# Moving the third layer norm of a decoder layer from GpSimd to ScalarE, and finishing its mean earlier

### What is the reference?

```python
x = _layernorm(x + attn(x, bv_q, bv_k, bv_v))            # 4 heads of 512, sigmoid scores, causal
x = _layernorm(x + xattn(x, ctx, ctx, Wq, Wk, Wv, Wo, bo, g))   # linear attention over the channels
x = _layernorm(x + ffn(x, router_w, A, B))               # top 2 of 4 experts of rank 16

def xattn(q, k, v, Wq, Wk, Wv, Wo, bo, g):               # 8 heads of 64, 256 channels, n = 2048
    qh, kh, vh = (project(w, a) for w, a in ((Wq, q), (Wk, k), (Wv, v)))
    qh = softmax(qh, axis=-2) * 64 ** -0.5
    kh = softmax(kh, axis=-1)
    context = einsum('bhdn,bhen->bhde', kh, vh)
    out = einsum('bhde,bhdn->bhen', context, qh)         # then Wo, bo, and a norm over the channels
```

### What was edited?

The third norm is applied by ScalarE (an activation with scale and shift, one for each tile of 2048 columns) in place of GpSimd (a tensor_scalar for each tile). In ScalarE's order it stands behind the exponentials of the third head (`h` = 2) and ahead of that head's last two key copies. VectorE finishes the mean of the third norm behind the key sum of the third head, and no longer ahead of the first norm's `ln_finish`. In `rest`, behind the last round, the norm moves to ScalarE too. A semaphore that nothing waited for is gone.

```diff
--- before.py
+++ after.py
@@ -228,7 +228,7 @@
         gated_ready = sem("gated_ready")
         gated_hi, gate_norm = sem("gated_hi"), sem("gate_norm")
         gate_order = sem("gate_order")
-        x2_normed, x3_begun = sem("x2_normed"), sem("x3_begun")
+        x2_normed = sem("x2_normed")
 
 
         RAW = [("c", 0), ("c", 1), ("c", 2), ("c", 3), ("ct", 0), ("ct", 1), ("ct", 2), ("ct", 3)]
@@ -688,6 +688,13 @@
                 act.wait_ge(*freed(i, "mt", h, 2))
                 activation(m_part[:, h, HI, :], msum, ACT.Copy).then_inc(m_hi, 1)
 
+            def x3_norm(i):
+
+                act.wait_ge(ln_nmr[2], i)
+                for t in range(CT_):
+                    activation(x2[:, t, :], x2[:, t, :], ACT.Identity, bias=nmr[:, 2, t:t + 1],
+                               scale=rstd[:, 2, t:t + 1]).then_inc(ln_done[2], 1)
+
             def mid_copies(i):
                 act.wait_ge(*full(i, "mid"))
                 activation(midt[0:ARW, :], bank("mid")[0:ARW, 0:T],
@@ -829,6 +836,8 @@
                 et_hi_parts(i, 2, 0)
                 et_hi_parts(i, 2, 1)
                 exp_keys(i, 2, [3])
+                if ffn:
+                    x3_norm(i)
                 et_hi_parts(i, 2, 2)
                 exp_keys(i, 3, [0])
                 et_hi_parts(i, 2, 3)
@@ -941,13 +951,6 @@
                 v = e_buf[:, (n % 4) * 512:(n % 4 + 1) * 512].rearrange("p (h d) -> p h d", h=LH)
                 tt(v, v, qrden[:, n % 2, :].unsqueeze(2).to_broadcast([P, LH, LD]),
                    ALU.mult).then_inc(q_norm, 1)
-
-            def x3_norm(i, t):
-                if t == 0:
-                    pool.wait_ge(ln_nmr[2], i)
-                    pool.sem_inc(x3_begun, 1)
-                nc.gpsimd.tensor_scalar(x2[:, t, :], x2[:, t, :], rstd[:, 2, t:t + 1], nmr[:, 2, t:t + 1],
-                                        ALU.mult, ALU.add).then_inc(ln_done[2], 1)
 
             def linear(i, nxt):
                 ahead = {6: lambda: c_split_lo(nxt, 0, [0]), 7: lambda: c_split_lo(nxt, 0, [1]),
@@ -978,11 +981,7 @@
                 if ffn:
                     root(i - 1, 2)
                 root(i, 0)
-                if ffn:
-                    x3_norm(i, 0)
                 x1_split_lo(i, 0)
-                if ffn:
-                    x3_norm(i, 1)
                 x1_split_lo(i, 1)
                 q_normed(i, 0)
                 q_normed(i, 1)
@@ -1402,6 +1399,8 @@
                 et_lo_parts(i, 2, 0)
                 et_lo_parts(i, 2, 1)
                 key_sum(i, 2)
+                if ffn:
+                    ln_finish(i - 1, 2)
                 residual(i, 3)
                 key_min(i, 3, 0)
                 residual_stats(i, 3)
@@ -1410,8 +1409,6 @@
                 ln_prepare(i, 0)
                 key_min(i, 3, 1)
                 et_lo_parts(i, 2, 2)
-                if ffn:
-                    ln_finish(i - 1, 2)
                 ln_finish(i, 0)
                 for c in range(CH):
                     for t in range(CT_):
```

### What does the profiler show before the change?

How to read it: one execution, slowest core, us unless ns; L and a number is a source line. 1 busy time by engine, 2 the same in 40 slices (tenths; PEclk the granted TensorE clock), 3 DMA queues, 4 the chain that set the end, 5 groups by cost and what they waited for, 6 DMA issues and landing times.

```text
span 2736.6 us, 50448 instructions
## 1 busy us (share of the span) xinstructions
PE 2478.8 (91%) x15298; PEld 2125.1 (78%) x15298; DVE 2139.2 (78%) x4444; ACT 1463.3 (53%) x4802; POOL 1093.3 (40%) x864
## 2 busy tenths in 40 slices
PE   4999989989998999989999899998998999899995
PEld 3887877878777787877878778787787877778784
DVE  6687877877788787877878778777787778878775
ACT  2473744727356373653737547374472735637363
POOL 4251532525345162442615425153352534516241
PEclk8999999999999999999999999999999999999998
DMA  5020221202112110121202212021120211211000
GB/s 195 32 81 14 86 70 63 86 27 84 53 63 88 67 63 33 63 93 63 78 17 86 70 63 86 11 87 67 63 86 29 84 51 63 88 67 64 31 32 32
DMA packets 51404, 176.33 MB, mean 64 GB/s; under 512 B 5024, under 2 KB 5152, under 8 KB 46752
## 3 DMA queue, kind: packets, MB, share of 16 engines
q1 hardware_dynamic: 51104, 172.70, 17.5%
HBM read 139.13 MB, written 33.55 MB: 63 GB/s over the span
## 4 chain that ended last, share of the span: by engine, by line
PE 61%; DVE 18%; ACT 12%; issue 8%; POOL 1%; DMA 0%; DVEq 0%; ACTq 0%; SPq 0%; POOLq 0%
PE bank L351 14%; PE bank L353 13%; PE bank L352 13%; PE bank L373 6%; PE bank L362 3%; ACT e_buf L733 3%; PE bank L395 2%; PE bank L486 2%; PE bank L512 2%; DVE xa L1161 2%; PE bank L542 2%; DVE t_part L1111 1%; ACT ybuf L773 1%; DVE e_buf L1238 1%; ACT e_buf L661 1%
## 5 line engine op out<-in xcount | busy, mean ns | idle before, releaser
L351 PE MATMUL bank<-ct_part,t_part 128*128 128x256 f32 x1024 | 324.9, 317 | 102.5 <-DVE t_part L1111 102.5
L733 ACT ACTIVATE e_buf<-bank,qmin 128x64 f32<-128x64 f32 x1024 | 311.7, 333 | 172.3 <-DVE e_buf L1238 172.2
L351 PE MATMUL bank<-m_part,t_part 128*128 128x256 f32 x1024 | 313.4, 306 | 32.3 <-DVE t_part L1286 31.6
L942 POOL TENSOR_TENSOR e_buf<-e_buf,qrden 128x512 f32<-128x512 f32 x256 | 270.4, 1059 | 127.2 <-DVE qrden L1253 120.1
L353 PE MATMUL bank<-ct_part,t_part 128*128 128x256 f32 x1024 | 305.2, 298 | 0.0
L352 PE MATMUL bank<-ct_part,t_part 128*128 128x256 f32 x1024 | 305.0, 298 | 0.0
L351 PEld LDWEIGHTS bank<-ct_part,t_part 128*128 128x128 f32 x1024 | 210.5, 206 | 112.6 <-DVE t_part L1111 100.1
L353 PE MATMUL bank<-m_part,t_part 128*128 128x256 f32 x1024 | 289.1, 282 | 0.0
L352 PE MATMUL bank<-m_part,t_part 128*128 128x256 f32 x1024 | 288.9, 282 | 0.0
L672 ACT ACTIVATE t_part<-bank 128x512 fp32r<-128x512 f32 x256 | 149.8, 598 | 257.1 <-PE bank L353 227.7
L927 POOL TENSOR_TENSOR xv<-xa,vb 128x512 f32<-128x512 f32 x128 | 165.7, 1310 | 289.4 <-PE bank L373 277.8
(11 more groups left out here) (149 smaller groups left out, 7452.2 us busy)
## 6 DMA issues: line engine op xcount, KB each, us to landing
xt_buf<-in_xt SPq DMA_DIRECT2D x64, 512.0 KB, 5.1
raw<-in_ctx SPq DMA_DIRECT2D x64, 512.0 KB, 5.9
xa<-in_x SPq DMA_DIRECT2D x64, 512.0 KB, 4.1
raw<-in_ctxt SPq DMA_DIRECT2D x64, 512.0 KB, 3.3
out<-x SPq DMA_DIRECT2D x32, 1024.0 KB, 4.0
vb<-in_bv_v SPq DMA_DIRECT2D x1, 1024.0 KB, 7.5
x<-in_bt SPq DMA_DIRECT2D x1, 1024.0 KB, 8.9
x<-in_art SPq DMA_DIRECT2D x1, 544.0 KB, 7.8
```

The source lines that it names most:

```text
L351: mm(dst, stat(HI), mov(HI), start=first, stop=False)
L733: one = activation(e_buf[:, o + h * LD:o + (h + 1) * LD], bank("q", s)[:, h * LD:(h + 1) * LD], ACT.Exp, bias=qmin[:, s % 2, h:h + 1], sca ...
L942: tt(v, v, qrden[:, n % 2, :].unsqueeze(2).to_broadcast([P, LH, LD]), ALU.mult).then_inc(q_norm, 1)
```

### What were the times without the change?

| | us |
|---|---|
| median of three runs | 2740.32 (2739.36 to 2741.2) |
| the profiled execution | 2738.28, span 2736.6 |
| TensorE matmul busy | 2478.8 (91%) |
| VectorE busy | 2139.2 (78%) |
| ScalarE busy | 1463.3 (53%) |
| GpSimd busy | 1093.3 (40%) |

### What did the forecast say?

Most of a round was taken as TensorE-bound, but waiting for VectorE where the change acts. Savings of 1.2, 1.6 and 1.2 us made 4.0 us in each of 15 rounds, 60 us: 2680 us, between 2655 and 2708.

### Faster or slower?

Run time went down by 2.3%.

The changed kernel takes 2677.24 us (median; 2676.83 to 2678.14) against 2739.84 us before, run beside it: ratio 0.9772, 95% interval 0.9755 to 0.9789, so 62.6 us less. The profiled execution of after took 2676.88 us, its span is 2675.1 us, and its mean granted TensorE clock is 0.972 (0.968 before).

What follows compares the result with a forecast made beforehand.

Steps and rivals of the forecast that it cites:

- the collision to its price: VectorE's first-norm pieces beside GpSimd's third norm: two take 2.67 us; about 4.1 us of GpSimd work would leave from under VectorE.
- the second pause: TensorE's 2.52 us wait for the next t_part low half, queued behind VectorE's pieces; about 1.6 us a round would go.
- The terms of the sum: Per round: about 1.2 us from the first pause, 1.6 from the second, 1.2 of low clock; 4.0 us in all.
- The first pause: TensorE's 1.33 us wait for a t_part low half behind VectorE's pieces; about 1.2 us a round would go.
- The clock term: Behind TensorE's pauses, the shorter pause would save about 1.2 us of low clock a round, from roughly 3.4 us at 0.50 to 0.75.
- Every idle microsecond is followed by a slow one: After TensorE's pauses the granted clock is 0.50 for a stretch, so idle time is followed by slow time.
- Little is given back: What follows in the round is a chain that shifts as a whole, so little of the 4.0 us would be lost.
- ScalarE's hole: A 6.06 us hole before the third head's third key copy hides two norm tiles of about 4.3 us, some 0.8 to spare.

### Why was the prediction right on the time, and where its reason was too wide?

The forecast was 2680 us (2655 to 2708); the kernel took 2677.24 us, against 2739.84 before.

**The main cause, as the runs show it: in the kernel before, the first GpSimd tile of the third norm started 0.11 us ahead of VectorE's first-norm pieces and held them up until it was done.** Two pieces took 2.67 us instead of 1.00. The delay pushed the four pieces behind them into GpSimd's next operation, the low half of the normed `xa` (3.94 us instead of 1.91), and TensorE waited 1.33 and then 2.52 us a round for the keys' low halves that stand between the pieces. Taking that start away gives about 49 us of the 62.6, in whichever direction: with the mean alone finished earlier, so that the tile ends before the pieces start, the kernel took 2689.28 us; with the mean finished later, so that the pieces start first, 2689.84 us; with the change in and dummy tiles started 0.42 us behind the first piece, 2690.07 us. In the part of a round that holds the change (from the third norm's root on GpSimd to the second norm's) that is 3.9 to 4.2 of the 4.6 us saved. The Trainium skill, SBUF — State Buffer, section "Who interferes with whom", says that VectorE and GpSimd share a pair of ports, which VectorE uses for an operation in a two-port mode (it names `tensor_scalar` among those that can enter one) or with two inputs in SBUF; that the one which issues first holds the pair for its whole instruction; and that issue order decides who blocks. The traces agree with that rule, with 2.67 us for two pieces where the tile was first and 1.00 us where the pieces were. In which mode the pieces ran, no trace shows.

**The step that failed is the one from the collision to its price.** The prediction had 4.1 us of GpSimd work to be taken out from under VectorE, both tiles alike. Dummy tiles, as much GpSimd work at the same places in GpSimd's order, cost the changed kernel 13 us and not 62, since the first now started 0.42 us behind the first piece: the amount of work beside the pieces is not the price, the order of the starts is. And the second pause was a knock-on of the first tile: the second tile began 0.3 us before the end of the four pieces that the pause hung on. In the part that holds the change the dummies cost 0.4 us a round (90.39 against 90.03 us), where the change had saved 4.6.

**The move to ScalarE adds about 12 us of the 62.6**, the difference to the early mean alone (2689.28 us). In the part that holds the change it is 0.4 us a round (90.03 against 90.40 us), some 5.5 us in 15 rounds. The rest lies in the part with the expert gates (72.89 against 73.45 us), where the change does nothing itself. It isn't ScalarE that earns it: with both tiles left on GpSimd but run ahead of the first norm's root, beside VectorE's additions, minima and statistics, the kernel took 2678.93 us, and the intervals of the two overlap. What both have in common is that the second tile no longer runs behind the pieces; that this is what the 0.4 us are is argued, not shown by a run with that tile alone moved.

**The terms of the sum came out near.** The first pause gave 1.33 us a round (1.2 forecast), the second 1.50 (1.6 forecast; what is left, 1.02 us, now waits for a copy of ScalarE). The clock term was forecast at 1.2 us and measured 1.4: nine matmuls laid into the longer pause of the old kernel, which shortened no wait, brought this part of a round from 94.58 to 93.22 us. Their 14.6 us in all are less, 1.0 us a round, since the part with the gates grew by 0.4 us. Together the terms are 4.2 of the 4.6 us by which this part became shorter, where 4.0 were forecast; some 0.3 us are not accounted for.

**"Every idle microsecond is followed by a slow one" was too wide.** The low clock came behind the pair of pauses (1.33 and 2.52 us) in 14 of 15 rounds of the kernel before; in the first round the clock stayed at 1.00 behind pauses of 1.36 and 2.51 us, and the part that holds them took 93.18 us, not 94.69. Behind single pauses of 1.02 us (the changed kernel) and 1.67 us (the mean later) it stayed at 1.00 too.

**"Little is given back" was somewhat too good.** Some 0.4 us a round are, in the part with the expert gates, where the low clock behind TensorE's pause lasts longer in some rounds than in others (mean granted clock 0.57 in one round's 8 us, 0.79 in another's). What is left is 4.2 us a round, 63 us in 15 rounds. That the forecast came within 3 us is partly luck: the sum was 0.6 us a round too small, and it took nothing off for what is given back, which is 0.4 us. Why that low clock lasts longer in some rounds was not tested.

**ScalarE's hole was read rightly.** The two wide norms took 4.09 us (4.3 by the forecast) and ended 1.20 us before the next copy (0.8 by the forecast), so nothing on ScalarE was put off.

### What carries over to other kernels?

When a VectorE operation shows two durations in one trace, see what GpSimd had begun at its start, and by how little: a tile that starts a tenth of a microsecond ahead of a run of pieces can cost all rounds their length, and moving the small operation that releases it by about a microsecond, either way, cured most of it here. Before moving work to another engine, try it on the same engine beside operations that it doesn't hold up. Follow a delay to the operation that it is pushed into, since the second wait often belongs to the first collision.

### What was not expected of the hardware?

- Finishing a small operand later made the kernel 49.2 us faster (2689.84 against 2739.03 us), because it let the other engine start first.
- Nine matmuls of no use made the kernel 14.6 us faster (2724.25 against 2738.82 us). In 14 of 15 rounds of the kernel before, pauses of 1.33 and 2.52 us, whose ends lie 4.65 us apart, were followed by a granted clock of 0.50, its lower level of 1.2 GHz; in the first round the same pauses (1.36 and 2.51 us) were not, and single pauses of 1.02 us (the changed kernel) and 1.67 us (the late mean) at the same place were not.
- VectorE's additions with one operand in PSUM ran beside GpSimd's tiles at their usual speed (1.29 us for two), while a VectorE operation of two columns with both inputs in SBUF took 1.17 us instead of 0.15 beside one.
